# Moving the aggregate of the batch statistics five images sooner, and giving ScalarE the first and third chunk of the last image

### What does this kernel compute?

```python
def _quant_ste(x, bits):
    n = float(2 ** (bits - 1) - 1)
    s = jnp.max(jnp.abs(x)) + 1e-12
    xq = jnp.round(x / s * n) / n * s
    return x + jax.lax.stop_gradient(xq - x)

def _bn(x, gamma, beta):
    mean = jnp.mean(x, axis=(0, 2, 3), keepdims=True)
    var = jnp.var(x, axis=(0, 2, 3), keepdims=True)
    return (x - mean) * jax.lax.rsqrt(var + EPS) * gamma[None, :, None, None] + beta[None, :, None, None]

# x: (32, 128, 56, 56) float32; _qconv quantizes x and w to 8 bits, then convolves 3x3 with padding 1
out = _qconv(x, w1)
out = jax.nn.relu(_bn(out, gamma1, beta1))
out = _bn(_qconv(out, w2), gamma2, beta2)
out = jax.nn.relu(out + x)
```

### Which lines change?

`aggregate_others` now runs behind image 26 and covers the sets of images 0 to 25. The sets of images 26 to 30 are written to five places beside the ones of the last image, scaled there by `scale_late` in the last image, and read by the last `bn_aggr`, which takes 48 numbers instead of 33. ScalarE measures chunks 0 and 2 of the last image instead of 0 and 1; VectorE counts chunks 1 and 3 instead of 2 and 3, and `count` of chunk 1 stands ahead of the third combine. GpSimd waits for each chunk's measures by itself instead of for both.

```diff
--- before.py
+++ after.py
@@ -40,7 +40,8 @@
 CN2 = CP * W2
 
 NESTED = [(p, c) for p in range(1, B) for c in (0, 2) if (p, c) != (B - 1, 2)]
-BY_ACT = (0, 1)
+BY_ACT = (0, 2)
+LATE = 5
 COUNTED = B * CH - len(BY_ACT)
 HALVES = ((0, 30), (30, H))
 FIRST = ((0, 16), (16, 30), (30, H))
@@ -159,8 +160,9 @@
         x_max = sets[:, 2 * CH * 2 * 6:]
         others = sets[:, 2 * CH * 2 * 6:2 * CH * 2 * 6 + 3]
         LAST = (CH + len(BY_ACT)) * 2 * 6 - 3 * len(BY_ACT)
-        last_sets = sets[:, LAST:2 * CH * 2 * 6 + 3]
-        free = 2 * CH * 2 * 6 + 3
+        free = 2 * CH * 2 * 6 + 3 + 3 * LATE
+        late = sets[:, free - 3 * LATE:free].rearrange("p (b s) -> p b s", s=3)
+        last_sets = sets[:, LAST:free]
         sums = sets[:, free:free + 2 * len(BY_ACT)]
         squares = sets[:, free + 2 * len(BY_ACT):free + 3 * len(BY_ACT)]
 
@@ -412,8 +414,8 @@
                     add_cols(p + 1, h, 0, PAIRS // 2 + 1)
                     if (p + 1, c - 1) in NESTED:
                         add_cols_odd(p + 1, c - 1)
-            pool.wait_ge(measured, len(BY_ACT))
             for k in range(len(BY_ACT)):
+                pool.wait_ge(measured, k + 1)
                 own_set = last_sets[:, 3 * k:3 * k + 3]
                 first, second = sums[:, k:k + 1], sums[:, len(BY_ACT) + k:len(BY_ACT) + k + 1]
                 nc.gpsimd.tensor_tensor(squares[:, k:k + 1], first, first, ALU.mult).then_inc(squared, 1)
@@ -609,9 +611,9 @@
                         act.wait_ge(pivot_ready, 1)
                         measure(0, 0)
                     elif p == B - 1 and c == 2:
-                        measure(1, 0)
-            measure(0, 1).then_inc(measured, 1)
-            measure(1, 1).then_inc(measured, 1)
+                        measure(0, 1).then_inc(measured, 1)
+            measure(2, 0)
+            measure(2, 1).then_inc(measured, 1)
             act.wait_ge(var_ready, 1)
             nc.scalar.activation(v("root"), v("var_eps"), ACT.Sqrt).then_inc(rooted, 1)
 
@@ -776,24 +778,31 @@
 
             def count(g):
                 p, c = divmod(g, CH)
+                at = 2 if (p, c) == (B - 1, 1) else c
                 dve.wait_ge(combined, g + 1)
                 for e in range(2):
-                    op = nc.vector.bn_stats(stats[:, p % 2, 2 * c + e, :], y1_chunk(g)[:, 2 * e:2 * e + 2, :])
+                    op = nc.vector.bn_stats(stats[:, p % 2, 2 * at + e, :], y1_chunk(g)[:, 2 * e:2 * e + 2, :])
                 op.then_inc(counted, 1)
 
             def aggregate_others():
 
+                dve.wait_ge(aggregated, B - 1 - LATE)
+                nc.vector.memset(others[:, 0:1], float((B - 1 - LATE) * HW))
+                nc.vector.memset(late[:, :, 0:1], float(HW))
+                link(nc.vector.bn_aggr(others[:, 1:3], triples[:, 0:B - 1 - LATE, :].rearrange("p b s -> p (b s)")))
+                link_later(nc.vector.tensor_scalar(others[:, 2:3], others[:, 2:3], float((B - 1 - LATE) * HW), None, ALU.mult))
+
+            def aggregate(p):
+                dve.wait_ge(counted, (p + 1) * CH)
+                into = triples[:, p, 1:3] if p < B - 1 - LATE else late[:, p - (B - 1 - LATE), 1:3]
+                nc.vector.bn_aggr(into, stats[:, p % 2].rearrange("p c s -> p (c s)")).then_inc(aggregated, 1)
+
+            def scale_late():
+
                 dve.wait_ge(aggregated, B - 1)
-                nc.vector.memset(others[:, 0:1], float((B - 1) * HW))
                 for k in range(len(BY_ACT)):
                     nc.vector.memset(last_sets[:, 3 * k:3 * k + 1], float(2 * CN))
-                link(nc.vector.bn_aggr(others[:, 1:3], triples[:, 0:B - 1, :].rearrange("p b s -> p (b s)")))
-                link_later(nc.vector.tensor_scalar(others[:, 2:3], others[:, 2:3], float((B - 1) * HW), None, ALU.mult))
-
-            def aggregate(p):
-                dve.wait_ge(counted, (p + 1) * CH)
-                nc.vector.bn_aggr(triples[:, p, 1:3],
-                                  stats[:, p % 2].rearrange("p c s -> p (c s)")).then_inc(aggregated, 1)
+                link_later(nc.vector.tensor_scalar(late[:, :, 2:3], late[:, :, 2:3], float(HW), None, ALU.mult))
 
             def scale2_of(mean, var):
 
@@ -818,14 +827,16 @@
             for g in range(B * CH):
                 p, c = divmod(g, CH)
                 combine(g)
-                if g >= B * CH - CH + len(BY_ACT):
-                    count(g)
-                elif 0 < g <= B * CH - CH:
+                if 0 < g <= B * CH - CH:
                     count(g - 1)
                 if c == 1 and p > 0:
                     aggregate(p - 1)
-                    if p == B - 1:
+                    if p == B - 1 - LATE:
                         aggregate_others()
+                if p == B - 1 and c == 1:
+                    scale_late()
+                if p == B - 1 and c not in BY_ACT:
+                    count(g)
                 if c % 2 == 1 and p + 1 < B:
                     add_half(p + 1, c // 2)
```

### What did one profiled run look like?

How to read it: one execution, slowest core, us unless ns; L and a number is a source line. 1 busy time by engine, 2 the same in 40 slices (tenths; PEclk the granted TensorE clock), 3 DMA queues, 4 the chain that set the end, 5 groups by cost and what they waited for, 6 DMA issues and landing times.

```text
span 594.0 us, 10757 instructions; the slowest of 8 cores (590.3 to 594.0 us)
## 1 busy us (share of the span) xinstructions
PE 398.3 (67%) x4314; PEld 302.0 (51%) x4314; DVE 509.9 (86%) x837; ACT 269.7 (45%) x255; POOL 286.1 (48%) x268
## 2 busy tenths in 40 slices
PE   0000000000699999999999999999999999879600
PEld 0000000000268878778887877888787667546400
DVE  1199998677979999999999999999999978758383
ACT  0000000000047566665756666575666477657364
POOL 4000000000069999999999999999999500000000
PEclk9999999999999999999999999999999999989965
DMA  8999999999705999999999980000000299999998
GB/s 244 334 342 342 342 338 343 335 347 333 255 1 189 266 331 339 329 335 318 341 314 332 329 289 10 1 2 1 1 2 2 71 299 334 335 338 340 331 357 297
DMA packets 18337, 148.33 MB, mean 250 GB/s; under 512 B 2160, under 2 KB 3696, under 8 KB 7792
## 3 DMA queue, kind: packets, MB, share of 16 engines
q1 hardware_dynamic: 17424, 146.26, 73.8%
q10 hardware_dynamic: 864, 1.39, 0.8%
HBM read 113.92 MB, written 33.72 MB: 249 GB/s over the span
## 4 chain that ended last, share of the span: by engine, by line
DVE 50%; DMA 23%; issue 11%; PE 8%; ACT 3%; SPq 1%; another core or an unknown queue 1%; POOL 0%; ACTq 0%; DVEq 0%
DVE ring L781 17%; DVE ring L774 15%; DMA ring<-x 12%; DMA ring<-y_spill 7%; PE psum L546 6%; DVE ring L695 6%; DVE u L750 6%; DMA ring<-gamma_rows 4%; ACT ring L633 2%; SPq L329 1%; DVE triples L795 1%; PE psum L445 1%; ACT q L624 1%; DVE tops L774 1%
## 5 line engine op out<-in xcount | busy, mean ns | idle before, releaser
L404 POOL TENSOR_TENSOR ring<-ring 128x392 f32<-128x392 f32 (+1 forms) x128 | 187.9, 1469 | 24.7 <-ACT ring L602 15.8
L579 ACT ACTIVATE q<-ring,numbers 128x1680 uint16<-128x1680 f32 (+1 forms) x62 | 105.5, 1701 | 120.6 <-DVE numbers L738 120.6
L512 PE MATMUL psum<-q,w_t 128*128 128x196 f16 x1512 | 153.6, 249 | 0.1
L602 ACT COPY ring<-psum 128x588 f32<-128x588 f32 (+1 forms) x128 | 92.7, 724 | 111.3 <-PE psum L500 66.8
L385 POOL TENSOR_TENSOR ring<-q 128x420 f16<-128x420 f16 (+1 forms) x65 | 59.7, 918 | 161.2 <-DVE q L761 161.2
L512 PEld LDWEIGHTS psum<-q,w_t 128*128 128x128 f16 x1512 | 132.9, 96 | 0.3 <-DVE tops L774 0.3
L781 DVE BATCH_NORM_STATS2 ring<-ring 128x6 f32<-128x392 f32 x252 | 129.3, 552 | 0.1
L774 DVE CUSTOM_DVE_ANT_0 ring<-psum,ring 128x784 f32<-128x784 f32 x128 | 122.4, 957 | 2.0 <-POOL ring L404 1.9
L695 DVE TENSOR_REDUCE ring<-ring 128x1 f32<-128x3136 f32 x29 | 97.8, 3413 | 16.2 <-DMA ring<-x 16.2
L445 PE MATMUL psum<-w_t 128*128 128x384 f16 x92 | 19.2, 353 | 111.2 <-DVE ring L732 110.6
L465 PE MATMUL psum<-u,w_t 128*128 128x392 f16 x256 | 86.2, 337 | 0.2 <-DVE u L750 0.2
(11 more groups left out here) (104 smaller groups left out, 284.4 us busy)
## 6 DMA issues: line engine op xcount, KB each, us to landing
ring<-x SPq DMA_DIRECT2D x46, 1568.0 KB, 35.6
y_spill<-ring SPq DMA_DIRECT2D x17, 1568.0 KB, 13.9
ring<-y_spill SPq DMA_DIRECT2D x15, 1568.0 KB, 28.2
out<-ring SPq DMA_DIRECT2D x13, 392.0 KB, 6.2
ring<-x SPq DMA_DIRECT2D x12, 392.0 KB, 24.4
ring<-x_own SPq DMA_DIRECT2D x3, 1568.0 KB, 40.6
ring<-y_spill SPq DMA_DIRECT2D x2, 784.0 KB, 7.9
ring<-y_spill SPq DMA_DIRECT2D x1, 1498.0 KB, 8.4
```

The costliest lines, as they stand in the source:

```text
L404: nc.gpsimd.tensor_tensor(here[:, 0:2 * rows].rearrange("p (r k) n -> p r k n", k=2), here[:, 2:4].rearrange("p (r k) n -> p r k n", r=1). ...
L512: mm = pe.matmul(bank, w1_t[:, ODD_ROW * row + 5 * k + weight, :], rows(c, row + 2 * k)[:, :, AT_COL[at_col]:AT_COL[at_col] + W2], start=( ...
L579: nc.scalar.activation(pixels(p, lo, hi), pixels_in(p, lo, hi), ACT.Identity, bias=v("raised"), scale=v("x_steps")).then_inc(q_ready, 1)
L602: nc.scalar.copy(shared[:, g % 2, 2:2 + parts], shared_psum[:, g % 2, 0:parts]).then_inc(shared_out, 1)
```

### How fast was the old version?

| | us |
|---|---|
| median of 3 runs | 594.86 |
| lowest and highest run | 594.56, 638.4 |
| the profiled execution, its own time | 595.75 |
| its span on the slowest core | 594.0 |
| spans of the 8 cores | 590.3 to 594.0 |

### What was predicted before the run?

It took TensorE to pace the first convolution, with VectorE's order of work deciding the last image. A 0.3 us later last aggregate plus a 0.5 us stall made 0.8 us more, unhidden: 595.6 us, range 593.9 to 597.3.

### Faster or slower?

Run time stayed within half a per cent, up by 0.26%.

The changed kernel takes 596.38 us (median), the kernel before 594.71 in the same comparison: a ratio of 1.0026, 95% interval 1.0016 to 1.0036. That is slower by 1.55 us (0.95 to 2.1). One run in eight of either kernel lies near 640 us with a lower clock; these are left out.

A forecast was written before the change was run, and what follows sets the result against it.

The forecast's parts named there:

- a stall of TensorE in image 26: Image 26: the moved aggregate delays VectorE's addition of rows to about 451.7, TensorE wants it at 451.18; about 0.5 us, once.
- a later set in the last image: Last image: ScalarE's third-chunk set is ready near 472.95; the last aggregate starts later and reads 15 numbers more, 0.3 us later.
- the start of the third combine: Last image, VectorE: third combine starts near 469.1 instead of 468.7 us, with 0.9 us out and 0.95 and 0.15 in.
- the 0.15 us for scaling the five late sets: Last image, VectorE: scaling the late sets ahead of the third combine adds 0.15 us.
- The rest of the path: Last image, third combine to last aggregate: ScalarE's two passes of 0.94 us end near 472.1, then GpSimd takes 0.8.
- The step that VectorE would gain next to nothing in the last image: Last image: GpSimd and TensorE hold the fourth combine until about 470.55, its count ends near 472.6; VectorE alone gains 0.1 us.
- The way to a faster kernel that the prediction named: Image 26 absorbs the aggregate wholly, ScalarE and GpSimd finish sooner, part of the last image's 0.9 us is gained: 594.2 us.

### Why was the prediction right in its direction and its two causes, and short in both sizes?

It forecast 0.8 us more, for two reasons: a stall of TensorE in image 26, and a later set in the last image. Measured were 1.55 us more (0.95 to 2.1) by the times and 1.36 by the traces, and both reasons are the ones that the runs show. The 0.2 us between the two figures lie within the interval.

**The main cause is the stall of TensorE in image 26: 0.72 us, once.** VectorE's addition of rows for the next image was put off by the moved aggregate, from 1.43 to 2.18 us behind the start of GpSimd's two additions, and so from ahead of the second of these to behind its start (420.82 against 420.58). It then had to wait for the end of that, and TensorE, which reads its result, began its half image at 422.13 instead of 421.41 us. With the move alone the kernel took 0.15% longer (0.06 to 0.24), with a stretch of 0.74 us more between the first matmul and the last aggregate. With the same aggregate behind the fourth chunk of the same image the stall was gone, and the stretch 0.74 us shorter than the changed kernel's. With 20 aggregates in the one place the kernel took 14.7 us more than before, with 20 in the other as much as before.

The prediction had 0.5 us for this, and that term was mis-sized. It let the addition end 3.3 us behind the start of GpSimd's two additions and let TensorE start at that moment. The addition ended 3.40 us behind it (418.64 to 422.04): GpSimd's two took 2.96 us, and the addition of rows ended only 0.44 us behind them. TensorE started 0.09 us later still.

**The second cause is the third chunk on ScalarE: 0.56 us.** A combine is VectorE's adding of a chunk into the buffer. ScalarE can measure the third chunk only when it is combined; two passes and GpSimd's three small operations follow, and the last aggregate waited 0.65 us for them. With ScalarE's chunks set back alone, the last aggregate stood 7.95 us behind the first combine of the last image instead of 8.50 (before: 7.94). With ScalarE's chunks changed alone, it stood at 8.62. This part is shown by the traces and not by the times: with the chunks changed alone the kernel took 0.06% longer than before (-0.03 to 0.16), and with them set back alone 0.15% (0.06 to 0.24), against 0.26% (0.16 to 0.36) for the whole change.

The prediction had 0.3 us for it, with the longer last aggregate; the traces have 0.56 + 0.07. The step that failed is the start of the third combine, forecast 0.4 us later than before and measured 0.74 later (4.64 us behind the first combine against 3.90). By the prediction's own terms (0.9 us out, 0.95 and 0.15 in) it would have been 0.2 us later, so the 0.4 was also a slip in the sum, and it came nearer to the truth by luck. The term that was mis-sized is the 0.15 us for scaling the five late sets. That operation lasted 0.65 us: it started at 467.25, while GpSimd's addition ran until 467.88, and ended at 467.90. The prediction had seen that an addition of VectorE can wait for GpSimd, but gave the scaling of five numbers the length of a scaling of one. A scaling of one number isn't held up: in image 26 it lasted 0.15 us (from 420.74) in the midst of GpSimd's addition (420.58 to 421.60), and 0.15 us every time in the kernel with 20 aggregates there. No run here tries why five are held and one is not. The rest of the path was as forecast: from the third combine to the last aggregate it took 3.86 us (forecast 3.9). By an estimate from these rows, without the 0.50 us of waiting in the scaling the last aggregate would have come 0.06 us later than before and not 0.56. The third chunk on ScalarE is what put the last aggregate behind this path; with ScalarE's chunks set back, the same scaling of 0.65 us cost nothing.

**The step that VectorE would gain next to nothing in the last image was right.** It held that the fourth combine waits for GpSimd and TensorE, and that VectorE's last count would then leave it 0.1 us ahead. The fourth combine did wait for GpSimd's sum (0.20 us), and VectorE's last count ended at 471.97, after which its own work would have let the last aggregate start 0.06 us sooner than before. The prediction did not see that the third combine is bound in the same way. About 0.9 us of work left the stretch between the second and the third combine, and the chain of waits before showed VectorE alone there. But the third combine needs GpSimd's sum, which ended only 0.14 us ahead of it before, and again where the aggregate was moved and ScalarE's chunks left as they were; in the changed kernel it ended 0.88 us ahead (467.88, 468.76), because there VectorE came late. With the aggregate out of the way, ScalarE's chunks as before and no stall, the stretch was 305.77 us, the same as before. The way to a faster kernel that the prediction named, 594.2 us by a part of those 0.9 us, was not there. What held the sum back can be read from the kernel before: TensorE's last matmul of the third chunk's shared part ended at 466.22, but ScalarE was in its first measuring pass (465.88 to 466.83) and copied the part only then (466.83), and GpSimd's sum followed at 467.54. A copy ahead of that pass could start about 0.6 us sooner; this is an estimate from these rows, and no run tried it.

The Trainium skill, in "SBUF — State Buffer", section "Who interferes with whom", says that a VectorE instruction with two inputs in SBUF and a GpSimd instruction that reads SBUF exclude each other for a whole instruction, that a VectorE instruction in a two-port mode and GpSimd do so too, and that the order of issue decides who waits. By that rule, the trace agrees: in image 26 GpSimd's second addition began first (420.58 against 420.82) and the addition of rows ended 0.44 us behind it, while GpSimd's own next operation (L387) lasted 1.26 us instead of 0.92 as VectorE's addition was finishing. The scaling of five numbers has one input and ended 0.02 us behind GpSimd's addition in the last image; that it was in a two-port mode, no run here shows.

### What carries over to other kernels?

Work that is moved out of a critical tail into a steady loop is free only where the engine waits anyway; look there for an instruction that lasts longer in one place than in another, because a wait inside an instruction is not listed as idle time. Here one place of the loop took 20 aggregates for nothing and another charged 0.72 us for each. Before taking work out of a chain, look at what else the next step needs and how close behind it comes: here a sum of another engine ended 0.14 us ahead of it, no more than the hand-over between the two engines takes, and nothing was left to gain. And a measure handed to a second engine is safer on an early chunk than on one whose result comes just ahead of the end: here the third chunk in place of the second made the last step wait 0.65 us.

### What did the runs show of the hardware that I had not expected?

The wait of VectorE for GpSimd is inside the instruction's own duration and quite exact. The same addition (128x812, f16) lasted 0.58, 0.86, 1.14 and 1.22 us, by where GpSimd's addition stood, and ended 0.43 to 0.51 us behind the end of that. A scaling of 128x5 numbers lasted 0.65 us and ended 0.02 us behind the end of GpSimd's addition, where one of 128x1 lasted 0.15 us with such an addition running. So the same aggregate turned into 0.72 us of stall or into nothing, depending on whether it carried the addition past the start of GpSimd's next one.
